# Attention and expert layer on eight cores: the last group's negative maxima in two halves, and new orders of work

**Profile.** One profiled execution on the slowest core, in us unless ns is written; L12 is line 12 of the kernel. 1 busy time (PEld: TensorE's weight loads), 2 busy tenths in 40 slices (PEclk: granted clock), 3 DMA queues, 4 the chain that ended last, 5 costly groups with the idle time before them and its releaser, 6 DMA issues.

```text
span 110.5 us, 3036 instructions; the slowest of 8 cores (109.6 to 110.5 us)
## 1 busy us (share of the span) xinstructions
PE 102.6 (93%) x1233; PEld 60.5 (55%) x1233; DVE 88.6 (80%) x206; ACT 84.1 (76%) x134; POOL 61.7 (56%) x95
## 2 busy tenths in 40 slices
PE   5977899899999999999999999988999989999980
PEld 2324844357436535654564555854595758746770
DVE  5455979999999999999999998999998991322241
ACT  4265388868967985998859799957999979998420
POOL 8276169989601200477992957675329588592500
PEclk9999999999999999999999999999999999999999
DMA  1999992000000000000000000000000000000002
GB/s 27 242 258 311 301 290 83 0 0 6 0 0 0 12 0 0 6 0 6 0 6 6 0 6 0 0 12 0 0 6 3 3 9 0 0 6 0 0 0 95
DMA packets 2493, 4.68 MB, mean 42 GB/s; under 512 B 432, under 2 KB 1072, under 8 KB 2480
## 3 DMA queue, kind: packets, MB, share of 16 engines
q1 hardware_dynamic: 2064, 3.84, 11.1%
q10 hardware_dynamic: 416, 0.66, 2.5%
HBM read 4.17 MB, written 0.26 MB: 40 GB/s over the span
## 4 chain that ended last, share of the span: by engine, by line
PE 48%; DVE 36%; DMA 5%; ACT 3%; issue 2%; POOL 2%; SPq 0%; DVEq 0%
DVE pmax L862 21%; PE ybank L1125 13%; PE banks L1158 7%; PE banks L993 6%; PE banks L957 6%; PE banks L1106 4%; DMA pT<-in_x 4%; DVE neg_rows L875 3%; DVE wsum L900 3%; POOL rstd L470 2%; DVE xn L817 2%; PE banks L978 2%; PE banks L1063 2%; DVE stats L806 2%; DMA qs<-neg_rows 1%
## 5 line engine op out<-in xcount | busy, mean ns | idle before, releaser
L862 DVE TENSOR_REDUCE pmax<-banks 128x2 f32<-128x1024 f32 (+1 forms) x40 | 47.5, 1216 | 1.0 <-PE banks L957 0.4
L715 ACT ACTIVATE pT<-banks 128x896 f32<-128x896 f32 (+1 forms) x40 | 36.2, 945 | 6.1 <-PE banks L1005 5.6
L588 POOL TENSOR_TENSOR ssum<-sim 128x512 f32<-128x512 f32 x16 | 17.0, 1068 | 10.3 <-DVE wsum L900 10.1
L957 PE MATMUL banks<-ks,qs 24*128 24x512 f32 (+2 forms) x96 | 18.3, 440 | 0.7 <-DVE pmax L862 0.5
L1125 PE MATMUL ybank<-pT,vaug 128*32 128x128 f32 (+7 forms) x256 | 18.8, 412 | 0.0
L993 PE MATMUL banks<-qs,ks 26*128 26x448 f32 (+7 forms) x128 | 15.8, 355 | 0.5 <-DMA qs<-neg_rows 0.3
L900 DVE SCALAR_TENSOR_TENSOR wsum<-ssum,best,wsum 128x512 f32<-128x512 f32 x16 | 13.1, 828 | 1.3 <-ACT wsum L758 1.2
L957 PEld LDWEIGHTS banks<-ks,qs 32*128 32x128 f32 (+1 forms) x96 | 7.7, 182 | 10.7 <-DVE pmax L862 5.7
L601 POOL TENSOR_TENSOR coef<-coef,wsum 128x512 f32<-128x512 f32 x8 | 10.7, 1332 | 4.4 <-DVE wsum L900 4.1
L993 PEld LDWEIGHTS banks<-qs,ks 26*128 26x128 f32 x128 | 8.5, 182 | 7.3 <-ACT pT L715 2.4
L1106 PE MATMUL banks<-xnT,ffn_in 128*128 128x512 f32 x24 | 12.4, 618 | 0.0
(11 more groups left out here) (116 smaller groups left out, 183.5 us busy)
## 6 DMA issues: line engine op xcount, KB each, us to landing
ffn_in<-in_ffn_in SPq DMA_DIRECT2D x1, 768.0 KB, 9.1
ffn_out<-in_ffn_out SPq DMA_DIRECT2D x1, 640.0 KB, 8.6
pT<-in_x SPq DMA_DIRECT2D x2, 256.0 KB, 4.6
pT<-in_rope ACTq DMA_DIRECT2D x1, 512.0 KB, 8.4
pT<-in_rope SPq DMA_DIRECT2D x1, 512.0 KB, 9.8
simw<-in_simw SPq DMA_DIRECT2D x1, 384.0 KB, 8.6
res<-in_own SPq DMA_DIRECT2D x1, 256.0 KB, 8.1
out<-res SPq DMA_DIRECT2D x1, 256.0 KB, 2.1
```

Source lines behind the costliest of these rows:

```text
L588: g.tensor_tensor(ssum[:, m % NSS, :, :], s[:, h, 0:XI].unsqueeze(2).to_broadcast([P, XI, NKEYS]), s[:, RH + h:RH + h + 1, :].to_broadcast ...
L715: a_.activation(pT[:, q % NPT, heads[0]:heads[-1] + 1, 0:cols.shape[2]], cols, ACT.Exp, scale=SCALE)\
L862: v.tensor_reduce(dst, pair(("mx", h, k)).rearrange("p b (s w) -> p b s w", w=wd), axis=AX.X, op=ALU.max).then_inc(out_sem, 1)
L957: ins = t_.matmul(bank[:, slot, at:at + wd], qs[r, h, i * P:(i + 1) * P], ks[r, h, k0:k0 + wd], start=at == 0, stop=False, skip_group_chec ...
```

**Timings so far.**

| what | before |
|---|---|
| median of 3 runs | 113.06 us (112.97 to 113.9) |
| the profiled execution's own time | 113.2 us |
| its span, slowest core | 110.5 us (cores: 109.6 to 110.5) |
| PE busy | 102.6 us (93%) |
| DVE busy | 88.6 us (80%) |
| ACT busy | 84.1 us (76%) |
| POOL busy | 61.7 us (56%) |
| granted clock of TensorE | 1.00 on the slowest core |

**Task.**

```python
xn = _layernorm(x)
# attention (16 heads, Dh = 8)
q, k, v = jnp.split(xn @ Wqkv, 3, axis=-1)        # then heads, and rope on Q and K
scores = jnp.einsum('bhqd,bhkd->bhqk', Q, K) / math.sqrt(Dh)
scores = jnp.where(causal, scores, finfo.min)
y = softmax(scores, axis=-1) @ V                   # per head
attn = y @ Wproj
# ffn
sc, ix = top_k(einsum(xn @ Wq, keys), 8)           # for two halves of the key, 4 heads
scores, pk = top_k(all pairs of sc, 8)
w = silu(xn . down_embed[idx]) * softmax(scores)
mlp = silu(xn @ Wg + bg) * (xn @ Wu + bu) @ Wd + bd
out = x + attn + mlp + sum(w * up_embed[idx])
```

**Change tried.** For group 3 alone, `ng` becomes two tasks of two heads each: `ng.3.0` needs only the reductions of heads 0 and 1, `ng.3.1` those of heads 2 and 3. Each has its own place in `neg` and `neg_rows`, its own two DMAs and its own semaphore, and `sc` waits for that of its half. `neg` is set to zero once on GpSimd, since a half fills only half of the 32 columns that are transposed. The lists of tasks of all engines are new; their contents are otherwise the same. The list of TensorE has 24 tasks with a `+` where there were 27.

```diff
+HALVED = (3,)
@@ the end of PE_ORDER, from the last mx on
-mx.3.8@23
-+sc.2.1.1@01 pv.2.0 pv.2.2 sc.2.3.1@45 +sc.2.3.0@23 sl.0.1@0 ct.1@1 ac.8.0 ct.0@0 sc.2.4.0@23 +sc.3.0.1@45 pv.2.1
-pv.2.3 sc.3.4.0@23 +sc.3.4.1@01 sc.2.4.1@45 ac.5 ac.4 sc.3.0.0@01 sc.3.2.0@45 +sc.3.2.1@23 pv.2.4 pv.3.0 sc.3.1.1@01
-+sc.3.1.0@45 pv.3.4 pv.3.2 sc.3.3.0@23 +sc.3.3.1@45 ac.8.1 ct.2@0 pv.3.1 pv.3.3 ct.3@0 sl.1.0@1 sl.1.1@4 ac.6 ac.7
-ac.9.0 ac.9.1
+mx.3.9@01 +sc.3.4.0@45 pv.2.3 sl.0.0@2 ct.0@3
+sc.2.4.1@01 +sc.3.2.0@45 pv.2.2 ct.1@2 ac.4 sc.3.2.1@01 +sc.3.1.0@45 sc.3.4.1@23 pv.2.4 pv.3.2 sc.3.3.0@01
++sc.3.3.1@23 ac.8.0 ac.5 ac.8.1 sc.3.0.0@45 +sc.3.1.1@01 sc.3.0.1@23 pv.3.4 pv.3.3 pv.3.1 pv.3.0 ct.2@4 sl.1.0@5
+ct.3@2 sl.1.1@3 ac.6 ac.7 ac.9.1 ac.9.0
@@ the end of DVE_ORDER
-mr.3.1 mr.3.7 kp.2.1 mr.3.9 kp.2.2 ci.1 mr.3.8 ng.3 yd.0.0 kp.2.3 kp.3.0 ge.0 ge.1 kp.3.1 ci.2 yd.0.1 kp.3.2 kp.3.3
-ge.2 ci.3 ge.3 yd.1.0 yd.1.1 Ot
+kp.2.1 mr.3.7 ci.0 ng.3.0 kp.2.2 mr.3.5 mr.3.9 ng.3.1 ge.0 kp.2.3 yd.0.1 ge.1 yd.0.0 kp.3.0 kp.3.1 ci.2 kp.3.2 kp.3.3
+ci.3 ge.2 ge.3 yd.1.1 yd.1.0 Ot
@@ SyncE: the moves of the negative maxima
-                    h, a = n
-                    w.wait_ge(done["ng"], rank("ng", h))
+                    h, a, *half = n
+                    w.wait_ge(done["ng"], rank("ng", h, *half))
                     wait_rows(w, h)
-                    r = HG * NQ * a
-                    sp.dma_start(qs_f32[TERM_ROWS + a::ROWS, h, :], neg_rows[r:r + HG * NQ, h, :])\
-                        .then_inc(negmax_loaded[h], 16)
+                    heads = unit_heads(half[0]) if half else range(HG)
+                    r = len(heads) * NQ * a
+                    first = TERM_ROWS + a + ROWS * heads[0]
+                    sp.dma_start(qs_f32[first:ROWS * (heads[-1] + 1):ROWS, h, :],
+                                 neg_rows[r:r + len(heads) * NQ, SLOT[h, *half], :])\
+                        .then_inc(negmax_loaded[h, *half], 16)
@@ VectorE: the negative maxima
-                    h, = n
-                    w.wait_ge(done["mr"], RANK[MAX_LAST[h]])
-                    low = nmax[:, h, :, :].rearrange("p a i -> p (a i)")
-                    for whole in (neg[:, h, 0, :], low):
-                        k = mark(v.tensor_reduce(whole, pmax[:, h, :, :, :].rearrange("p a i c -> p (a i) c"),
+                    h, *half = n
+                    w.wait_ge(done["mr"], RANK[MAX_LAST[tuple(n)]])
+                    heads = unit_heads(half[0]) if half else range(HG)
+                    heads = slice(heads[0], heads[-1] + 1)
+                    k0 = (heads.stop - heads.start) * NQ
+                    rows = neg[:, SLOT[tuple(n)], :]
+                    high = rows[:, 0:k0]
+                    low = nmax[:, h, heads, :].rearrange("p a i -> p (a i)")
+                    for whole in (high, low):
+                        k = mark(v.tensor_reduce(whole, pmax[:, h, heads, :, :].rearrange("p a i c -> p (a i) c"),
                                                  axis=AX.X, op=ALU.max, negate=True))
@@ TensorE: the scores
-                    w.wait_ge(negmax_loaded[gr], 16 * 2)
+                    w.wait_ge(negmax_loaded[part_of(gr, half)], 16 * 2)
```

More of the change, by code:

```diff
@@ L114 @@
 PE_ORDER = """
[L115 to L124, removed]
@@ L125 @@
-+sc.2.1.1@01 pv.2.0 pv.2.2 sc.2.3.1@45 +sc.2.3.0@23 sl.0.1@0 ct.1@1 ac.8.0 ct.0@0 sc.2.4.0@23 +sc.3.0.1@45 pv.2.1
-pv.2.3 sc.3.4.0@23 +sc.3.4.1@01 sc.2.4.1@45 ac.5 ac.4 sc.3.0.0@01 sc.3.2.0@45 +sc.3.2.1@23 pv.2.4 pv.3.0 sc.3.1.1@01
-+sc.3.1.0@45 pv.3.4 pv.3.2 sc.3.3.0@23 +sc.3.3.1@45 ac.8.1 ct.2@0 pv.3.1 pv.3.3 ct.3@0 sl.1.0@1 sl.1.1@4 ac.6 ac.7
-ac.9.0 ac.9.1
+wu.0@6 xt.0@6 fl.4 vm.0@6 qk.1@0 fl.0 xt.1@1 su@2 qk.0@3 qk.2@1 sm.0@2 sm.1@0 sm.2@3 sq.1.0@2 gt.0@0 sq.0.0@4 dn.2@1
+mx.0.4@45 mx.0.6@23 vm.1@0 dn.1@1 fl.2 mx.0.3@45 mx.0.5@01 mx.0.2@23 sm.3@6 sq.1.1@4 sq.2.0@5 fl.1 mx.0.7@23 mx.0.9@45
@@ new lines @@
++mx.0.8@01 dn.3@6 sq.0.1@2 fl.6 mx.0.1@45 mx.0.0@23 gt.2@0 gt.3@1 mx.1.7@45 dn.0@0 sq.2.1@6 gt.1@2 fl.5 mx.1.6@01
++mx.1.5@45 sc.0.0.0@23 up.1@6 up.0@0 mx.1.3@23 sc.0.1.1@45 sq.0.2@6 mx.1.0@01 +sc.0.0.1@45 mx.1.4@23 sq.1.3@6
+mx.1.8@45 pv.0.0 mx.1.9@01 +sc.0.3.0@23 sq.2.3@6 mx.1.1@45 +mx.1.2@23 sc.0.2.1@01 sq.2.2@6 sq.1.2@0 up.2@1 sc.0.4.0@45
+mx.2.0@23 wu.2@6 mx.2.9@01 +sc.0.2.0@45 fl.7 sq.0.3@6 mx.2.8@23 sc.0.1.0@45 mx.2.6@01 pv.0.2 mx.2.5@45 sc.0.4.1@23
+fl.3 up.3@6 mx.2.2@01 +sc.0.3.1@23 mx.3.3@45 pv.0.1 sc.1.0.1@23 +mx.3.2@01 pv.0.4 mx.2.3@45 +sc.1.0.0@23 pv.0.3
@@ new lines @@
+sc.1.1.0@01 +mx.2.1@23 sc.1.3.0@45 pv.1.0 sc.1.1.1@01 +mx.3.4@23 ac.0@6 mx.2.4@45 +sc.1.2.1@01 mx.2.7@23 pv.1.1
+sc.1.3.1@01 +sc.1.4.0@45 ac.3 sc.1.2.0@23 +mx.3.1@45 pv.1.3 mx.3.0@01 +sc.1.4.1@23 pv.1.2 sc.2.0.1@45 +mx.3.8@23
+sc.2.0.0@01 pv.1.4 sc.2.2.0@45 mx.3.6@23 ac.2 sc.2.3.1@01 +sc.2.1.0@45 mx.3.7@23 ac.1 sl.0.1@4 sc.2.4.0@23
++sc.2.1.1@01 pv.2.0 sc.2.3.0@45 +mx.3.5@01 pv.2.1 sc.2.2.1@23 mx.3.9@01 +sc.3.4.0@45 pv.2.3 sl.0.0@2 ct.0@3
+sc.2.4.1@01 +sc.3.2.0@45 pv.2.2 ct.1@2 ac.4 sc.3.2.1@01 +sc.3.1.0@45 sc.3.4.1@23 pv.2.4 pv.3.2 sc.3.3.0@01
@@ L129 @@
++sc.3.3.1@23 ac.8.0 ac.5 ac.8.1 sc.3.0.0@45 +sc.3.1.1@01 sc.3.0.1@23 pv.3.4 pv.3.3 pv.3.1 pv.3.0 ct.2@4 sl.1.0@5
+ct.3@2 sl.1.1@3 ac.6 ac.7 ac.9.1 ac.9.0
 """
 ACT_ORDER = """
-ld.5 ld.3 sb Xt.0 pq kb Xt.1 Su qc.2 pk Sm.0 c0.1 Sm.3 Sm.1 c0.0 Sm.2 Vm.0 ea.1.0 ea.0.0 Sd.2 ea.0.1 c0.2 Sg.0 ea.1.1
-be.1 be.0 Vm.1 ea.2.1 ea.2.0 Sd.1 Sg.1 Sg.2 ln.0 ea.2.2 ea.2.3 we.0.0 we.0.1 we.0.2 Sd.3 Sd.0 Sg.3 ea.1.3 ui.0 ea.0.2
-ex.0.1.0 ea.1.2 ui.1 ex.0.0.1 be.3 ex.0.0.0 ea.0.3 ex.0.1.1 ui.2 ln.1 ex.0.2.1 ex.0.2.0 ex.0.3.1 we.0.3 ex.0.3.0
@@ L135 @@
[L135 to L139, removed]
+ld.5 ld.3 sb Xt.0 kb Xt.1 pk Su c0.1 pq Sm.0 Sm.1 c0.0 Sm.2 qc.2 ea.1.0 ea.0.0 Sg.0 Sd.2 Vm.1 Sd.1 Vm.0 c0.2 be.0
@@ new lines @@
+ea.1.1 ea.2.0 Sm.3 ln.0 we.0.0 be.1 ea.0.1 we.0.1 Sg.2 Sd.3 Sd.0 Sg.3 ea.2.1 Sg.1 ex.0.0.0 ui.1 ui.0 ex.0.1.1 ea.0.2
+ex.0.0.1 ea.1.3 we.0.2 ex.0.3.0 ea.2.3 ln.1 ex.0.2.1 we.0.3 ea.2.2 be.2 ea.1.2 ui.2 ex.0.4.0 we.1.0 ex.0.2.0 ex.0.1.0
+ea.0.3 we.1.1 ex.0.4.1 we.1.2 ex.0.3.1 ui.3 ex.1.0.1 ex.1.0.0 ex.1.1.0 ex.1.3.0 ln.2 ex.1.1.1 we.1.3 ex.1.2.1 we.2.0
+ex.1.4.0 ex.1.3.1 ex.1.2.0 we.2.1 be.3 ex.1.4.1 we.2.2 ex.2.0.1 ex.2.0.0 ex.2.2.0 ln.3 Yc.0.0 Yc.0.1 ex.2.1.0 ex.2.3.1
+yl.0.1 ex.2.1.1 ye.0.1 ex.2.4.0 ex.2.3.0 ex.2.2.1 we.2.3 ex.3.4.0 we.3.0 yl.0.0 ex.2.4.1 ye.0.0 ex.3.2.0 we.3.1
@@ L140 @@
+ex.3.2.1 ex.3.4.1 we.3.2 ex.3.1.0 ex.3.3.0 ex.3.3.1 we.3.3 ex.3.1.1 ex.3.0.1 ex.3.0.0 Yc.1.0 Yc.1.1 yl.1.0 yl.1.1
+ye.1.1 ye.1.0
 """
 DVE_ORDER = """
-z0 vy st.0 xv.0 st.1 xv.1 rp.1 sw.1 rv.1 rp.0 sw.0 v1.1 rv.0 tp.0 v1.0 tp.1 bs.0 sw.2 mr.0.6 mr.0.7 tp.3 mr.0.2 bs.1
-mr.0.3 zs.0 mr.1.7 mr.0.5 tp.2 mr.1.8 mr.0.9 mr.1.6 mr.0.0 mr.0.8 mr.0.1 mr.1.3 mr.0.4 bs.2 ng.0 mr.1.2 mr.1.5 mr.1.0
-kp.0.0 mr.1.4 bs.3 kp.0.1 mr.1.1 zs.1 kp.0.2 mr.1.9 mr.2.8 ng.1 mr.2.0 mr.3.2 mr.2.9 mr.2.1 kp.0.3 kp.1.0 mr.2.7
@@ L146 @@
-mr.2.5 mr.2.6 mr.2.2 kp.1.1 mr.2.3 kp.1.2 mr.2.4 zs.2 ng.2 mr.3.4 kp.1.3 mr.3.0 ci.0 mr.3.5 zs.3 mr.3.6 mr.3.3 kp.2.0
-mr.3.1 mr.3.7 kp.2.1 mr.3.9 kp.2.2 ci.1 mr.3.8 ng.3 yd.0.0 kp.2.3 kp.3.0 ge.0 ge.1 kp.3.1 ci.2 yd.0.1 kp.3.2 kp.3.3
-ge.2 ci.3 ge.3 yd.1.0 yd.1.1 Ot
+z0 vy st.0 xv.0 st.1 xv.1 rp.1 sw.1 rv.1 rp.0 v1.1 sw.0 rv.0 tp.1 v1.0 tp.0 tp.2 mr.0.4 sw.2 mr.0.6 bs.0 mr.0.3 mr.0.2
+mr.0.5 bs.1 zs.0 mr.0.7 mr.0.9 mr.0.8 mr.0.1 mr.0.0 kp.0.0 ng.0 mr.1.7 tp.3 mr.1.6 mr.1.5 zs.1 kp.0.1 mr.1.3 bs.3 bs.2
@@ L149 @@
+mr.1.0 mr.1.4 mr.1.8 mr.1.9 kp.0.2 mr.1.1 mr.1.2 kp.0.3 ng.1 mr.2.0 mr.2.9 mr.2.8 mr.2.6 mr.2.5 kp.1.0 mr.2.2 mr.3.3
+mr.3.2 mr.2.3 kp.1.1 mr.2.1 zs.2 kp.1.2 mr.3.4 mr.2.4 mr.2.7 ng.2 kp.1.3 mr.3.1 mr.3.0 kp.2.0 mr.3.8 ci.1 zs.3 mr.3.6
+kp.2.1 mr.3.7 ci.0 ng.3.0 kp.2.2 mr.3.5 mr.3.9 ng.3.1 ge.0 kp.2.3 yd.0.1 ge.1 yd.0.0 kp.3.0 kp.3.1 ci.2 kp.3.2 kp.3.3
+ci.3 ge.2 ge.3 yd.1.1 yd.1.0 Ot
 """
 POOL_ORDER = """
-sz kz e8 iz rs.0 q8 k8 rs.1 iw xo.1 xo.0 pm rq.2 vz cd.0 ss.0.0 ra.2 cd.1 df.0 w1.2 ss.0.1 df.1 cd.3 ss.0.2 bi.0 cd.2
@@ L153 @@
-hu.0 ss.0.3 df.3 ss.1.0 ss.1.1 hs.0.1 df.2 bi.1 hu.2 hu.1 hs.0.2 hs.0.3 ss.1.2 ss.1.3 hu.3 ss.2.0 ss.2.1 bi.2 hs.1.1
-hs.1.2 hs.1.3 ss.2.2 ss.2.3 ss.3.0 bi.3 cl.0 hs.2.1 cl.1 ss.3.1 ss.3.2 ss.3.3 hs.3.1 hs.2.2 hs.2.3 hs.3.2 cl.2 hs.3.3
-cl.3 rb
+pm sz iz kz rs.0 e8 k8 iw rs.1 q8 xo.0 vz xo.1 rq.2 cd.0 cd.1 ra.2 cd.2 w1.2 df.0 ss.0.0 df.1 ss.0.1 bi.0 cd.3 ss.0.2
+hu.1 hu.0 df.2 ss.0.3 ss.1.0 bi.1 ss.1.1 hu.2 hs.0.1 hs.0.2 df.3 ss.1.2 hs.0.3 ss.1.3 hu.3 rb ss.2.0 bi.2 hs.1.1
+ss.2.1 hs.1.2 ss.2.2 ss.2.3 hs.1.3 bi.3 cl.1 hs.2.1 ss.3.0 cl.0 hs.2.2 ss.3.1 ss.3.2 ss.3.3 hs.2.3 hs.3.1 hs.3.2 cl.2
@@ L156 @@
+hs.3.3 cl.3
 """
 SP_ORDER = """
-ld.0 ld.1 ld.2 ld.6 ld.4 ld.9 lm ld.7 ld.8 ld.10 ld.11 nr.0.0 nr.0.1 nr.1.0 nr.1.1 nr.2.1 nr.2.0 nr.3.0 nr.3.1 so
+ld.0 ld.1 ld.2 ld.6 ld.4 ld.9 lm ld.7 ld.8 ld.10 ld.11 nr.0.1 nr.0.0 nr.1.0 nr.1.1 nr.2.1 nr.2.0 nr.3.0.0 nr.3.1.0
+nr.3.1.1 nr.3.0.1 so
 """
@@ L248, with part_of @@
 assert [t[1:] for t in ACT_TASKS if t[0] == "we"] == HEADS
```

(28 more changed lines are left out.)

**Estimate beforehand.** TensorE and VectorE were taken as full to about 87 us, then TensorE and ScalarE. 113.06 - 0.7 (join wait and weight loads) + 0.3 (lost pairs, new orders) = 112.66 us; predicted 112.6 us, range 111.2 to 114.2 us.

**After the run.** Change in run time: -1.0%.

The changed kernel took 112.21 us (median of 17 runs, 111.43 to 122.65), the kernel before 113.1 us beside it. The ratio is 0.9898, with a 95% interval of 0.9862 to 0.9934: 1.0% faster, about 1.15 us by the ratio (0.75 to 1.56 us by its interval), 0.89 us by the two medians. The ratio leaves out 3 of the 17 runs, in which some cores were granted a lower clock, down to 0.833 in the run of 122.65 us. 112.6 us had been predicted, with a range of 111.2 to 114.2 us. The profiled execution took 112.12 us (113.2 before), with spans of 108.9 to 110.0 us (109.6 to 110.5 before).

The account below looks back on a forecast made before the run.

Parts of the forecast that it names:

- the gain that was in the sum: At the join near the end: 0.7 us gained, less 0.3 us allowed, taking 113.06 to 112.66 us.
- All orders are also new, which can move the full stretches by a few tenths either way.: Stretches where engines are full: new task orders shift the time a few tenths of a us, either sign.
- the late join: Where the TensorE-VectorE stretch passes to TensorE-ScalarE, about 87 us: last group's scores wait 0.34 us for the maxima rows' DMA.
- So the 0.34 us goes, and with the weight loads behind it perhaps 0.7 us.: TensorE at the last group's first scores, 89.44 us: DMA idle time vanishes, gaining perhaps 0.7 us with weight loads.
- I count none of it: Second set of negative maxima, 1.42 us more on VectorE before the second half's rows: hidden by some 5 us of TensorE work.
- The strongest way to the other side: Extra 1.42 us in VectorE's full stretch delays bank-freeing reductions, stalls add as much: about 115 us; slower by over 1%, 0.22.
- Three paired products fewer on TensorE, at most 0.50 us: Score or maximum products on TensorE: three fewer pairs, only about one joining different array rows, costing at most 0.50 us.

Follow-up runs that it names:

- three early moves: Changed kernel with TensorE's query product, ScalarE's first key part and VectorE's second part put back behind third qk product, copies and swap: 113.01 us, 1.0021 of the kernel before.

**Why the prediction came out near, and which of its steps failed.**

**The main cause.** The kernel became 1.0% faster (1.15 us by the ratio, 0.89 us by the medians, 0.80 us between the same two events in the traces, which lies inside the interval of the ratio). Most of it comes from the new order at the start of TensorE's list, `qk.2@1 qk.0@6` before and `qk.0@3 qk.2@1` after: the query product (`qk.0`) is issued ahead of the third qk product (`qk.2`). VectorE had stood idle for 0.73 us for that query product, at 15 us, in a row of work that feeds the first row maximum. With the wait gone the first maximum comes 17.18 us after the first statistics instead of 17.83 us, which is 0.65 of the 0.80 us. With this one order put back in the changed kernel the wait is back, and on the cores where nothing else is late the first maximum comes after 17.75 us instead of 17.17 us, and the last VectorE instruction after 102.3 us instead of 101.7 us (102.5 us in the kernel before). The halved maxima, which the change is named for, are not the source: from the first maximum to the end both kernels take the same within 0.2 us.

- **The time, 112.6 us, measured 112.21 us, and the direction** came out, with a gain of 0.5 us forecast where 0.89 to 1.15 us was measured. The range held it. The largest term of the measured gain, 0.65 us ahead of the first maximum, was missing from the sum, and the gain that was in the sum, 0.4 us near the end, came to 0.15 to 0.2 us. So the closeness is partly luck.
- **"All orders are also new, which can move the full stretches by a few tenths either way."** This is the step that failed. The new orders were taken for noise of no sign; one pair of products swapped at 14 us was worth some 0.6 us. The trace before already had the wait among VectorE's (0.7 us for TensorE's query product), and the whole change had the swap. The forecast looked at TensorE's idle time and at the late join only.
- **"So the 0.34 us goes, and with the weight loads behind it perhaps 0.7 us."** The DMA wait of 0.34 us at the last group's first scores did go, and the last value product ends 0.65 us earlier after the first maximum. But a wait of 0.36 us for a reduction came ahead of the last maximum product, and 0.44 us of the gain is given back by a second transpose of coefficients placed between the last value product and the last output product. What is left behind the first maximum is 0.15 to 0.2 us.
- **"I count none of it", said of the 1.42 us of VectorE work that a second set of negative maxima costs.** In the changed kernel the work that was to hide it was there: TensorE came to the second half's scores at 92.31 us, 5.3 us after the last maximum product, and did not wait for their rows. It was close: the last set ended at 90.00 us, and with the 2.24 us from that end to the landing in the kernel before (87.06 to 89.30 us) the rows landed at about 92.2 us, an estimate. But the extra work is not free by itself. The first set took 2.2 us (82.29 to 84.47 us), the second 1.3 us, and the last reduction is 3.3 us later in its stretch (65.1 us after the first for 61.8 us); the new orders hide that by doing scores of the first half meanwhile. With the halves alone in the old orders the last reduction started 1.6 us later, TensorE waited 0.85 us for a reduction, and the kernel took 1.0161 of the time before (1.0097 to 1.0225), of which 0.8 us shows in the traces. With the maxima whole again in the changed kernel, and the products moved to suit, the stretch behind the first maximum was 1.5 us longer. And with both kept but three early moves put back, which include the order of the two products, the ratio to the kernel before was 1.0021 (0.9982 to 1.0061). Halves and late orders are thus one change that about breaks even, neither of which pays alone as tried here.
- **The strongest way to the other side**, reductions pushed by the extra VectorE work and as much again in stalls, about 115 us: the halves alone in the old orders show the push and one such stall, at 113.83 us against 112.54 us for the kernel before beside it.
- **Three paired products fewer on TensorE, at most 0.50 us**: no run isolates it. TensorE's busy time up to 110.5 us on core 3 is 102.5 us after and 102.6 us before, so nothing of it is to be seen. The sum took 0.3 us for this and the new orders together, without working that number out.

**What to carry to other kernels.**

When a diff replaces the orders of all engines, split both traces at events that every kernel has (data landed, first maximum, last reduction, end) and compare the stretches; the named change may lie in one and the gain in another. Before forecasting, list the idle times of every engine that is full behind them, not just of the busiest, and look in the diff for the task that each waited for: a wait of 0.73 us ahead of a VectorE that is full from there on was worth some 0.6 us, while the removal of a wait of 0.34 us at a join came with a new one of 0.36 us. An early order is not a part that can be carried over: three early moves were worth 0.71 us with the changed kernel's other orders, and nearly the same three (ScalarE's copy for GpSimd's product stood at another place) lost 0.68 us with the old ones.

**What the runs showed of the hardware.**

A VectorE add of 128x512 with both inputs in SBUF took 2.08 us instead of 0.68 us while GpSimd multiplied 128x1024, and ended 0.55 us after it; with that product moved later the add took 0.69 us. It shows on small work too: the subtraction of 128x8 in the first set of negative maxima took 1.04 us for 0.17 us in the second, while this sum ran on GpSimd (changed kernel, core 3):

```profile
82.53 1.05 POOL L602 TENSOR_TENSOR ssum<-sim 128x512 f32<-128x512 f32 x1
```

Products of VectorE with one input from the banks, TensorE's output memory, were not held up: two of them took 1.29 us from 15.60 us on in the kernel before, beside this product of GpSimd, and as long in the changed kernel without it (core 3):

```profile
15.42 2.36 POOL L477 TENSOR_TENSOR pT<-qk_row,pT 128x1024 f32<-128x1024 f32 x1 [0.94 <-ACT qk_row L696]
```

An idle stretch of TensorE can cost more than its length, and not on all cores. With the early moves and GpSimd's product later in the kernel before, TensorE of one core was busy for 1.01 of 2.00 us at 26 to 28 us, with shorter gaps ahead; the granted clock then went from 1.00 to 0.50, which is 1.2 instead of 2.4 GHz, and was back at 1.00 by 36 us. That core needed 3 us more than one with the same gaps and a clock of 1.00 throughout. The Trainium skill, "TensorE: Matmul & The Clock Gate", Part 1, says that the gate has these two levels and follows how busy TensorE has been of late. The rows agree on the levels and, for this core, on the second point; the core that kept 1.00 had been busy for 1.00 of 2.00 us at the same place, so these rows do not show what decided between the two.
